# Six fp32 products become eighteen fp32r ones: the feed-forward up projection in high and low parts

## The chip, the cores and the metric

The kernel runs on the 8 cores of one Trainium2 chip in one launch. Two cores share each of the four sequences; both compute the whole of the first two residual blocks, and in the last two blocks each one its half of the rows. The metric is the device time of the slowest core, in microseconds (us). Engines are named as in the profile: PE (matrix products, with PEld for its weight loads), ACT, DVE, POOL (element-wise work and reductions) and SP, which issues the DMAs.

## The reference, cut to what matters

Four residual blocks, each `x + layernorm(f(layernorm(x)))`, on x of 4 x 1024 x 128: a delta-rule attention, a six-layer local transformer, a causal attention and a mixture of 16 experts. The change is in the second, which is the largest part of the time:

```python
for i in range(6):
    x = attn_layer(shift_tokens(x), Wqkv[i], q_scale[i], k_scale[i], Wo[i]) + x
    x = ffn_layer(shift_tokens(x), ln_g[i], ln_b[i], W1[i], b1[i], W2[i], b2[i]) + x

def ffn_layer(x, g, bln, W1, b1, W2, b2):      # x 256 wide per group, W1 128 x 682, W2 341 x 128
    xn = (x - mu) / sqrt(var + 1e-05) * g + bln
    a, gate = split(xn @ W1 + b1, 2, -1)
    return a * gelu(gate) @ W2 + b2
```

The attention has 16 heads of 64 in windows of 32, each looking at itself and the window before.

## The kernel before, in words

Stages a, b, c and d are the four residual blocks. Stage b (`stage_b`) works on S = 48 blocks of 128 tokens, 8 to a layer, six layers; the feed-forward part works on 24 groups f of two blocks (FG = 256 columns), 4 to a layer. Each engine has a list written out by hand: its `pair(k)` (POOL L1236, PE L1454, ACT L1704, DVE L1986) names the steps for two blocks in order, and the loop over `PAIRS` runs it. An engine never leaves its list's order; semaphores alone tie the lists together. The same block stands at another k in each list.

The steps that matter here, with the line of their instruction:

- PE: `qk_proj`, `v_proj` (L1307; weights split in high and low parts, three fp32r products each), `turn_qk` (L1338), `scores` (L1354, 128 small products), `turn_p` (L1368), `pv` (L1386), `out_proj` (L1400), `ff_turn` (L1411), `ff_back` (L1421), `ff_up` (L1440, in three calls n = 0, 1, 2 of two fp32 products each), `ff_down` (L1451).
- ACT: `square` (L1519), `copy_v` (L1530), `copy_k` (L1556), `exps` (L1613), `copy_p` (L1626), `ff_copy` (L1648), `norm_out` (L1664: writes xnT, the normed and turned input of the up projection, from PSUM; once a layer a one-column `ghalf` on L1659 ahead of it), `gelu` (L1676), `exp_table` (L812), `w_high` (L948).
- DVE: `chunk` (L1800 and L1804), `sum_sq` (L1813), `root` (L1851), `masks` (L1871), `maxima` (L1881), `shift_out` (L1891), `residual` (L1922), `gate` (L1970), `ff_residual` (L1982).
- POOL: `add` (L1189), `norm` (L1198), `shift` (L1211), `ff_norm` (L1223), `p_norm` (L1233), `x_low`, and `w_low` (L953), the low part of the next layer's Wqkv.

A group's feed-forward part goes `ff_turn`, `ff_copy`, DVE's moments and `root`, `ff_norm`, `ff_back`, `norm_out`, `ff_up`, `gelu`, `gate`, `ff_down`, `ff_residual`. ACT's part of a pair reads `square(., 0)`, `copy_v`, `copy_p`, `norm_out`, `copy_p`, `square(., 1)`, `exps`, `square(., 2)`, two `gelu`, two `copy_ot`, `square(., 3)`; DVE's reads `shift_out`, `residual`, `sum_sq(., 0)`, `chunk(., 1)` and goes on to `sum_sq(., 3)`, the gates and `ff_residual`. `chunk` and `sum_sq` wait for the `square` of their number.

w1 has two buffers, filled by SP a layer ahead; the keys kT have NK = 4 buffers, and `copy_k(s)` waits for `scores(s - 3)`. While stage b starts, ACT still finishes the last norms of stage a: `rest_of_first` (L1687) is called from points of ACT's list, as `seed_square` of block 1 (`write_x1`, `seeds`, `spread`) and `exps` of block 0 (`write_xn`, L603).

Of the kernel before, what the change touches and what calls it, by code (L numbers as in the profile page):

```python
# [109 lines left out]
def stage_a(nc, sem, banks, XA, zero_ident, ident_dram, x_dram, Wv, Wg, Wb, Wo, x1_dram, own, split):  # L110
# [29 lines left out]
    with ExitStack() as ctx:  # L140
# [62 lines left out]
        def state(c):  # L203
# [14 lines left out]
        vq_ready = sem("a_vq_ready")  # L218
        normed, r_ready, w_turned, wT_ready, turned, xT_ready, projected, v_ready, gb_ready = (
            sem("a_normed"), sem("a_r_ready"), sem("a_w_turned"), sem("a_wT_ready"), sem("a_turned"),  # L220
            sem("a_xT_ready"), sem("a_projected"), sem("a_v_ready"), sem("a_gb_ready"))
        rstd_ready, act_normed = sem("a_rstd_ready"), sem("a_act_normed")
        zp_ready = sem("a_zp_ready")
# [135 lines left out]
        def gpsimd(pool):  # L359
# [18 lines left out]
            pool.wait_ge(vq_ready, 2 * NG)  # L378
# [100 lines left out]
        def scalar(act):  # L479
# [15 lines left out]
            def copy_projected(g):  # L495

                for a in range(2):
                    act.wait_ge(projected, 2 * g + a + 1)
                    x = PV[2 * (g % 2) + a][:, 0:2 * NW].rearrange("p (u n) -> p u n", n=NW)
                    r = slice(4 * g + 2 * a, 4 * g + 2 * a + 2)  # L500
                    act.copy(V[:, r, :], x[:, :, 0:D]).then_inc(v_ready, 1)
                    act.copy(vq[:, r, :, 0:DK], x[:, :, KD:D].rearrange("p u (h j) -> p u h j", j=DK)).then_inc(vq_ready, 1)
                    act.activation(GB[:, r, :], x[:, :, D:NW], ACT.Sigmoid).then_inc(gb_ready, 1)
# [10 lines left out]
            def copy_phi(i):  # L514

                if i >= 2:

                    act.wait_ge(flipped, FLIPS.index(("gates", 1, 0) if i == 2 else ("queries", i - 3, 1)) + 1)
                x = QB[:, i % 2]
                spread_out = lambda t, n: t.rearrange("p h k -> p k h").unsqueeze(3).broadcast_to([P, DK, n, DK])  # L520
                act.wait_ge(p_read, i + 1)
                act.copy(PH[:, i, 0:KD].rearrange("p (h j) -> p h j", j=DK), pr[:, :, 0:DK])
                act.copy(x[:, :, 0:ND, :], spread_out(pr[:, :, DK:HZ], ND)).then_inc(ph_dve, 1)
                act.wait_ge(q_read, i + 1)
                act.copy(PH[:, i, KD:D].rearrange("p (h j) -> p h j", j=DK), prq[:, :, 0:DK])
                act.copy(x[:, :, ND:H, :], spread_out(prq[:, :, DK:HZ], NQ)).then_inc(ph_pool, 1)
# [18 lines left out]
            act.wait_ge(zp_ready, 1)  # L545
# [67 lines left out]
        def vector(dve):  # L613
# [31 lines left out]
            dve.wait_ge(v_ready, 2 * NG)  # L645
# [10 lines left out]
            dve.sem_inc(zp_ready, 1)  # L656
# [248 lines left out]
class ProjectionWeights:  # L905
# [5 lines left out]
    def __init__(self, sb, sem, Wqkv, scales, W1):  # L911
# [10 lines left out]
        self.high_ready, self.low_ready = sem("w_high_ready"), sem("w_low_ready")  # L922

# [33 lines left out]
def stage_b(nc, sem_of, banks, first, XA, identf, Wqkv, Wo, W1, W2, rot_dram, mask_dram, split, vectors_dram, front, small):  # L957
# [24 lines left out]
    NTAB, NK, NV = 4, 4, 4  # L982
# [6 lines left out]
    with ExitStack() as ctx:  # L989
# [40 lines left out]
        xnT = sb("xnT", [P, FG])  # L1030
# [3 lines left out]
        w1 = sb("w1", [P, 2, 2 * FI])  # L1034
# [4 lines left out]
        ff_in = [sem("ff_in%d" % k) for k in range(2)]  # L1039
        w_low_ready, svec_in = split.low_ready, split.svec_in  # L1040
# [23 lines left out]
        FF_LOADS = 6 + len(FK)  # L1064
# [12 lines left out]
        def _(sp):  # L1077
# [6 lines left out]
            def load_out(l, part):  # L1084
# [8 lines left out]
                elif part < 6:  # L1093
                    r = slice((part - 4) * FI, (part - 3) * FI)
                    sp.dma_start(w1[:, k, r], W1[l, :, r]).then_inc(ff_in[k], 16)
# [29 lines left out]
            for s in range(S):  # L1125
                l, m = s // NJ, s // 2 + 6
                later = 1 <= l < DEPTH - 1
                for a in range(2):
# [17 lines left out]
                if s == 1:  # L1146
                    for part in range(8):
                        load_out(1, part)
# [3 lines left out]
        def _(pool):  # L1152
# [137 lines left out]
        def _(pe):  # L1290
# [123 lines left out]
            def ff_back(f):  # L1414
# [4 lines left out]
                take(PS[1], xnT_ready, f + 1)  # L1419
# [9 lines left out]
            def ff_up(f, n):  # L1429
# [77 lines left out]
        def _(act):  # L1507
# [3 lines left out]
            def square(s, c):  # L1511
# [8 lines left out]
                if (s, c) in ((0, 2), (1, 1)):  # L1520
                    rest_of_first("squared block %d" % s)

            def copy_v(s, a):
# [7 lines left out]
                if (s, a) == (0, 1):  # L1531
                    rest_of_first("copied values of block 0")
# [10 lines left out]
            def copy_k(s, h):  # L1543
# [34 lines left out]
            def seed_square(s):  # L1578
# [5 lines left out]
                if s == 1:  # L1584
                    rest_of_first("seeded block 1")
# [21 lines left out]
            def exps(s, h):  # L1607
# [6 lines left out]
                if (s, h) == (0, 0):  # L1614
                    rest_of_first("exponentials of block 0")
# [34 lines left out]
            def norm_out(f):  # L1650
# [36 lines left out]
            def rest_of_first(where):  # L1687
# [7 lines left out]
                elif where == "seeded block 1":  # L1695
# [3 lines left out]
                elif where == "exponentials of block 0":  # L1699
# [79 lines left out]
        def _(dve):  # L1779
# [175 lines left out]

            def tail(f):
# [29 lines left out]
            def pair(k):  # L1986
# [11 lines left out]
                residual(2 * k - 6)  # L1998
                sum_sq(2 * k - 2, 0)
# [348 lines left out]
class ExpertWeights:  # L2348
# [4 lines left out]
    def __init__(self, sb, sem, split, small, W1, W2):  # L2353
# [10 lines left out]
        self.high_ready, self.low_ready = sem("d_w1_high_ready"), sem("d_w1_low_ready")  # L2364
# [24 lines left out]
def stage_d(nc, sem, ln, own, done, X3, Y, identf, experts, x_ready, out_dram):  # L2389
# [9 lines left out]
    with ExitStack() as ctx:  # L2399
# [59 lines left out]
        def _(pe):  # L2459
# [329 lines left out]
```

## Time and profile before

| | us |
|---|---|
| median of 3 runs (lowest, highest) | 1058.6 (1056.1, 1064.2) |
| the profiled execution's own time | 1054.8 |
| its span, slowest core | 1053.0 |
| spans of the eight cores | 1047.4 to 1053.0 |
| stage b, some 150 to 950 us of the span | POOL, DVE and PE each over nine tenths busy |

The span is the time from the first to the last instruction of the slowest core; 1.8 us lie around it. Durations of neighbouring instructions of one engine overlap by 0.1 us or more, so what an instruction costs its engine is the step from its start to the next one's start. A PE that shows as busy is not at its peak, as matmuls are pipelined.

### The profile page before, as it was taken

To read this page: it belongs to the slowest core of one execution; us is meant where nothing else is said; L and a number is where in the kernel's file an instruction comes from. 1 tells how busy PE (TensorE), PEld (TensorE's weight loads), DVE (VectorE), ACT (ScalarE), POOL (GpSimd) and SP (SyncE) were. 2 spreads that over 40 slices of the span, in tenths; PEclk is the share of its full clock that TensorE was granted. 3 is DMA by queue.
4 is the path that set the end of the run, shared out by engine and by line. 5 is a ranking of instruction groups with operands and counts; after the bars stand their busy time and mean duration, and the time that the engine had idled before them with its cause. 6 is when DMAs were issued, how large, how long until landed. Compare 5 with 4: busy or idle time off the path is not lost. (4 is left out here: it accounts for less than half of the span.)

```text
span 1053.0 us, 34348 instructions; the slowest of 8 cores (1047.4 to 1053.0 us)
## 1 busy us (share of the span) xinstructions
PE 858.1 (81%) x13247; PEld 728.4 (69%) x13247; DVE 906.8 (86%) x2292; ACT 757.9 (72%) x1631; POOL 828.4 (79%) x819
## 2 busy tenths in 40 slices
PE   2233124699899999999999999999999899867696
PEld 2133013488788878788878888778888788755596
DVE  8997998799899998899988999889999899646534
ACT  4245233688789978788978988788888799755343
POOL 3985769799999998899999999889999899610010
PEclk9557555899999999999999999999999999988799
DMA  3002100061012122021222112211211121104000
GB/s 83 0 1 71 40 8 21 21 175 41 29 58 63 54 71 76 15 62 58 77 67 63 50 27 71 77 52 58 73 50 46 56 68 37 43 1 110 1 1 11
DMA packets 43005, 52.24 MB, mean 50 GB/s; under 512 B 5918, under 2 KB 29276, under 8 KB 42716
## 3 DMA queue, kind: packets, MB, share of 16 engines
q1 hardware_dynamic: 42844, 50.04, 16.3%
q8 instruction: 107, 1.75, 0.7%
q14 instruction: 54, 0.44, 0.1%
HBM read 24.07 MB, written 0.79 MB: 24 GB/s over the span
## 5 line engine op out<-in xcount | busy, mean ns | idle before, releaser
L1189 POOL TENSOR_TENSOR b_qk<-b_qk,b_m 128x512 f32<-128x512 f32 x192 | 245.8, 1286 | 6.9 <-DVE b_m L1804 6.8
L1198 POOL TENSOR_TENSOR b_qk<-b_qk,b_rn 128x512 f32<-128x512 f32 x192 | 199.4, 1050 | 2.6 <-DVE b_rn L1851 2.6
L1813 DVE TENSOR_REDUCE b_ss<-b_sq 128x8 f32<-128x512 f32 x192 | 128.2, 678 | 9.1 <-ACT b_sq L1519 8.4
L1626 ACT COPY b_PTz<-Z 64x512 f32<-64x512 f32 x192 | 111.3, 580 | 23.9 <-PE Z L1368 22.2
L1338 PE MATMUL Z<-zero_ident,b_qk 128*128 128x128 f32 x768 | 116.5, 280 | 2.6 <-issue 1.4
L1338 PEld LDWEIGHTS Z<-zero_ident,b_qk 128*128 128x128 f32 x768 | 94.4, 144 | 25.1 <-issue 3.9
L1233 POOL TENSOR_TENSOR b_Sm<-b_Sm,b_rinv 128x512 f32<-128x512 f32 x96 | 100.6, 1048 | 7.7 <-DVE b_rinv L1908 7.5
L1386 PE MATMUL PV_PO<-b_PTz,b_VS 128*64 128x64 f32 x1536 | 96.9, 226 | 1.7 <-ACT b_PTz L1626 1.3
L1400 PEld LDWEIGHTS PV_PO<-b_OT,b_wo 128*128 128x128 f32 x768 | 93.1, 192 | 4.9 <-ACT b_OT L1639 1.2
L1400 PE MATMUL PV_PO<-b_OT,b_wo 128*128 128x128 f32 x768 | 93.6, 275 | 1.2 <-ACT b_OT L1639 1.1
L1386 PE MATMUL PV_PO<-b_PTz,b_V 128*64 128x64 f32 x1536 | 93.5, 222 | 0.0
L1519 ACT ACTIVATE b_sq<-PT_PQ 128x512 f32<-128x512 f32 x96 | 56.7, 591 | 49.0 <-PE PT_PQ L1307 48.4
L1386 PEld LDWEIGHTS PV_PO<-b_PTz,b_VS 128*64 128x64 f32 x1536 | 77.8, 137 | 18.4 <-issue 16.2
L1354 PE MATMUL PT_PS<-b_kT,b_qT 64*32 64x64 f32 x3072 | 73.0, 226 | 9.2 <-issue 9.2
L1354 PE MATMUL Z<-b_kT,b_qT 64*32 64x64 f32 x3072 | 72.3, 225 | 9.0 <-issue 7.7
L1386 PEld LDWEIGHTS PV_PO<-b_PTz,b_V 128*64 128x64 f32 x1536 | 78.2, 138 | 0.0
L1354 PEld LDWEIGHTS Z<-b_kT,b_qT 64*32 64x32 f32 x3072 | 63.2, 105 | 17.4 <-issue 13.1
L1800 DVE TENSOR_TENSOR b_qk<-PT_PQ,b_tab 128x512 f32<-128x512 f32 x96 | 65.9, 686 | 8.6 <-issue 4.1
L1211 POOL TENSOR_TENSOR b_Sm<-b_Sm,b_mx 128x512 f32<-128x512 f32 x48 | 50.4, 1049 | 26.3 <-DVE b_mx L1881 25.9
L1800 DVE TENSOR_TENSOR b_qk<-Z,b_tab 128x512 f32<-128x512 f32 x96 | 64.9, 676 | 7.0 <-ACT b_sq L1519 5.0
L1354 PEld LDWEIGHTS PT_PS<-b_kT,b_qT 64*32 64x32 f32 x3072 | 62.1, 105 | 10.0 <-issue 10.0
L1901 DVE TENSOR_REDUCE b_rs<-b_Sm 128x8 f32<-128x512 f32 x96 | 65.1, 678 | 1.7 <-ACT b_Sm L1613 1.4
(377 smaller groups left out, 2757.1 us busy)
## 6 DMA issues: line engine op xcount, KB each, us to landing
b_VS<-b_V SPq DMA_DIRECT2D x96, 192.0 KB, 2.6
raw<-in_L_ffn_Wqkv_dram SPq DMA_DIRECT2D x48, 192.0 KB, 2.8
b_VS<-b_V SPq DMA_DIRECT2D x96, 64.0 KB, 2.5
b_wo<-in_L_ffn_Wo_dram SPq DMA_DIRECT2D x24, 128.0 KB
b_w<-in_L_ffn_W_dram SPq DMA_DIRECT2D x12, 170.5 KB
a_X<-in_L_attn_x_dram SPq DMA_DIRECT2D x2, 512.0 KB, 4.1
b_rot<-in_rot_dram SPq DMA_DIRECT2D x1, 1024.0 KB, 5.0
raw<-in_L_ffn_W_dram SPq DMA_DIRECT2D x4, 256.0 KB, 3.0
```

The lines of the kernel that those rows point to most:

```text
L1189: pool.tensor_tensor(x, x, m2[:, c % 2, :], ALU.add).then_inc(summed, 1)
L1198: pool.tensor_tensor(x, x, rn[:, s % 2, 8 * c:8 * c + 8].unsqueeze(2).broadcast_to([P, 8, DH]), ALU.mult)\
L1233: pool.tensor_tensor(x, x, rinv[:, s % 2, 8 * h:8 * h + 8].unsqueeze(2).broadcast_to([P, 8, HALF]), ALU.mult)\
L1338: mm = pe.transpose(PT[g % 2][:, p * P:(p + 1) * P], qk[:, s % 2, (4 * g + p) * P:(4 * g + p + 1) * P], identf[:, :])
L1354: mm = pe.matmul(PS[a][lo:lo + WIN, P * c + HALF * u:P * c + HALF * u + HALF], qT[r, s % 2, 2 * c + b, WIN * w:WIN * w + WIN], kT[r, 2 * c ...
L1386: mm = pe.matmul(out[:, i], v, PTz[:, a, 2 * h + p // 2, i, p % 2, :, :].rearrange("p u t -> p (u t)"), start=True, stop=True)
L1400: mm = pe.matmul(PO[0][:, 0:P], wo[:, l % 2, p, :], OT[:, p, :], start=(p == 0), stop=(p == NP - 1))
L1519: act.activation(sq[:, c % 2, :], PQ[c % 2][:, :], ACT.Square).then_inc(squared, 1)
L1626: ins = act.copy(PTz[r, h, :, :, :, u, :].rearrange("p c i b t -> p (c i b) t"), PT[h][r, :].rearrange("p (c t) -> p c t", t=WIN))
L1800: dve.tensor_tensor(qk[:, s % 2, c * 512:(c + 1) * 512].rearrange("p (h d) -> p h d", d=DH), src, ctab, ALU.mult)
L1813: dve.tensor_reduce(ss[:, 8 * c:8 * c + 8, 0], sq[:, c % 2, :].rearrange("p (h d) -> p h d", d=DH), AX.X, ALU.add)\
L1901: dve.tensor_reduce(rs[:, 8 * h:8 * h + 8], half_of(s, h), AX.X, ALU.add).then_inc(p_summed, 1)
```

## The change

`ff_up` no longer multiplies in fp32. Each of its six products becomes three fp32r ones: high part of w1 by high part of x, low part of w1 by high part of x, high part of w1 by low part of x. For that:

- w1 has one buffer, and w1h and w1l hold its parts, made once per layer: the high part by ACT (`w1_high`, a copy of 128 x 682; layer 0 in `ff_copy(0)`, the others after the table load of the layer's last group), the low part by POOL (`w1_low`, a subtraction of 128 x 682, ahead of `ff_norm` of the layer's first group). SP loads a layer's w1 once the layer before is split.
- `norm_out` writes xnT rounded to fp32r. Then ACT waits for its own write and makes `rest` = bias - xnT (128 x 256), and DVE's new `ff_low` adds PSUM by scale to it: the low part xnl. `ff_low` stands after `residual` in DVE's list. PE waits for xnl before the third product of `ff_up(f, 0)`.
- kT has 2 buffers (NK = 2), and `copy_k(s)` waits for `scores(s - 1)`.
- In the first blocks ACT does `write_x1`, `seeds` and `spread` after `copy_v(1, 0)` instead of after `seed_square(1)`, and the last `write_xn` after `square(2, 3)` instead of after `exps(0, 0)`.
- Semaphores are saved: stage a drops three (waits that others include, or counts on `p_read`), stage d counts on those of w1.

```diff
--- before.py
+++ after.py
...
@@ -518,7 +515,7 @@
                 spread_out = lambda t, n: t.rearrange("p h k -> p k h").unsqueeze(3).broadcast_to([P, DK, n, DK])
-                act.wait_ge(p_read, i + 1)
+                act.wait_ge(p_read, i + 1 if i < L else L + 2)
                 act.copy(PH[:, i, 0:KD].rearrange("p (h j) -> p h j", j=DK), pr[:, :, 0:DK])
@@ -542,7 +539,7 @@
                         copy_flip(n)
-            act.wait_ge(zp_ready, 1)
+            act.wait_ge(p_read, L + 1)
             z = Zd[:, :].rearrange("p (h c k) -> p h c k", h=ND, k=DK)
@@ -653,7 +649,7 @@
                 step_dve(dve, run, i)
-            dve.sem_inc(zp_ready, 1)
+            dve.sem_inc(p_read, 1)
             for m in DVE_MAPS[0:2]:
@@ -920,6 +916,7 @@
         self.high_ready, self.low_ready = sem("w_high_ready"), sem("w_low_ready")
+        self.w1_high_ready, self.w1_low_ready = sem("w1_high_ready"), sem("w1_low_ready")
@@ -979,7 +976,7 @@
-    NTAB, NK, NV = 4, 4, 4
+    NTAB, NK, NV = 4, 2, 4
@@ -1027,16 +1024,22 @@
         xn = sb("xn", [P, 2, P])
-        xnT = sb("xnT", [P, FG])
+        xnT = sb("xnT", [P, FG], R32)
+        xnl = sb("xnl", [P, FG], R32)
+        rest = sb("rest", [P, FG])
         gg = sb("gg", [P, len(FK), FG])
         wo = sb("wo", [P, 2, NP, D])
-        w1 = sb("w1", [P, 2, 2 * FI])
+        w1 = sb("w1", [P, 2 * FI])
+        w1h = sb("w1h", [P, 2 * FI], R32)
+        w1l = sb("w1l", [P, 2 * FI], R32)
         w2 = sb("w2", [P, 2, len(FK), D])
         ff_in = [sem("ff_in%d" % k) for k in range(2)]
+        w1_in, w1_high_ready, w1_low_ready = sem("w1_in"), split.w1_high_ready, split.w1_low_ready
+        xnl_ready = sem("xnl_ready")
         w_low_ready, svec_in = split.low_ready, split.svec_in
@@ -1061,7 +1064,7 @@
-        FF_LOADS = 6 + len(FK)
+        FF_LOADS = 4 + len(FK)
         PAIRS = range(-7, S // 2 + 10)
@@ -1092,7 +1095,10 @@
                     r = slice((part - 4) * FI, (part - 3) * FI)
-                    sp.dma_start(w1[:, k, r], W1[l, :, r]).then_inc(ff_in[k], 16)
+                    if l >= 1 and part == 4:
+                        sp.wait_ge(w1_low_ready, l)
+                    sp.dma_start(w1[:, r], W1[l, :, r]).then_inc(w1_in, 16)
                 else:
@@ -1133,6 +1139,8 @@
                         load_out(l + 1, 2 * (s % NJ - 4) + a)
+                    if s == 6:
+                        load_out(1, 4 + a)
                 if s == S - 3:
@@ -1144,7 +1152,7 @@
                 if s == 1:
-                    for part in range(8):
+                    for part in (0, 1, 2, 3, 6, 7):
                         load_out(1, part)
@@ -1211,10 +1219,17 @@
+            def w1_low(l):
+                pool.wait_ge(w1_high_ready, l + 1)
+                pool.tensor_tensor(w1l[:, :], w1[:, :], w1h[:, :].bitcast(F32), ALU.subtract).then_inc(w1_low_ready, 1)
             def ff_norm(f):
                     return
+                if f % (NJ // 2) == 0:
+                    w1_low(f // (NJ // 2))
                 s = 2 * f + 5
@@ -1416,7 +1431,7 @@
                 pe.wait_ge(f_normed, f + 1)
-                take(PS[1], xnT_ready, f + 1)
+                take(PS[1], xnl_ready, f + 1)
                 for q in range(2):
@@ -1432,12 +1447,15 @@
                 if n == 0:
-                    pe.wait_ge(ff_in[l % 2], 16 * FF_LOADS * (l // 2 + 1))
-                    pe.wait_ge(xnT_ready, f + 1)
+                    pe.wait_ge(w1_low_ready, l + 1)
+                    pe.wait_ge(xnT_ready, 2 * f + 1)
                 take(PS[n % 2], *((gelued, 3 * f + 2), (gated, 3 * f + 1), (gated, 3 * f + 3))[n])
                     lo = a * FI + c * P
-                    mm = pe.matmul(PS[n % 2][0:FK[c], k * FG:(k + 1) * FG], w1[:, l % 2, lo:lo + FK[c]], xnT[:, :], start=True, stop=True)
+                    for i, (w, x) in enumerate(((w1h, xnT), (w1l, xnT), (w1h, xnl))):
+                        if n == 0 and k == 0 and i == 2:
+                            pe.wait_ge(xnl_ready, f + 1)
+                        mm = pe.matmul(PS[n % 2][0:FK[c], k * FG:(k + 1) * FG], w[:, lo:lo + FK[c]], x[:, :], start=(i == 0), stop=(i == 2))
                 mm.then_inc(up_mm, 1)
@@ -1517,7 +1535,7 @@
                 act.activation(sq[:, c % 2, :], PQ[c % 2][:, :], ACT.Square).then_inc(squared, 1)
-                if (s, c) in ((0, 2), (1, 1)):
+                if (s, c) in ((0, 2), (1, 1), (2, 3)):
                     rest_of_first("squared block %d" % s)
@@ -1528,8 +1546,8 @@
                 act.copy(V[:, s % NV, 8 * a:8 * a + 8, :], PQ[a][:, :].rearrange("p (h d) -> p h d", d=DH)).then_inc(v_copied, 1)
-                if (s, a) == (0, 1):
-                    rest_of_first("copied values of block 0")
+                if (s, a) in ((0, 1), (1, 0)):
+                    rest_of_first("copied values of block %d" % s)
@@ -1547,9 +1565,9 @@
                     act.wait_ge(zeroed, 7)
-                if s >= 3:
-                    act.wait_ge(scored, s - 2)
+                if s >= 1:
+                    act.wait_ge(scored, s)
                 keys = PT[h][:, :].rearrange("p (c t) -> p c t", t=P)
@@ -1581,8 +1599,6 @@
                 act.activation(seed2[:, c], seed[:, c], ACT.Square).then_inc(seeded, 1)
-                if s == 1:
-                    rest_of_first("seeded block 1")
@@ -1611,8 +1627,6 @@
                 act.activation(x, x, ACT.Exp).then_inc(exped, 1)
-                if (s, h) == (0, 0):
-                    rest_of_first("exponentials of block 0")
@@ -1642,6 +1656,8 @@
                     return
+                if f == 0:
+                    w1_high(0)
                 act.wait_ge(f_turned, f + 1)
@@ -1663,6 +1679,9 @@
                                scale=ghalf[:, l % 2:l % 2 + 1]).then_inc(xnT_ready, 1)
+                act.wait_ge(xnT_ready, 2 * f + 1)
+                act.activation(rest[:, :], xnT[:, :].bitcast(F32), ACT.Identity, bias=bcol[:, l:l + 1], scale=-1.0)\
+                   .then_inc(xnT_ready, 1)
@@ -1675,10 +1694,19 @@
+            def w1_high(l):
+                act.wait_ge(w1_in, 32 * (l + 1))
+                if l > 0:
+                    act.wait_ge(up_mm, 3 * NJ // 2 * l)
+                act.copy(w1h[:, :], w1[:, :]).then_inc(w1_high_ready, 1)
             def exp_table(f):
                     load_exp_ln(nc, act)
+                    if (f + 1) % (NJ // 2) == 0 and f < NF - 1:
+                        w1_high((f + 1) // (NJ // 2))
                 if f == AHEAD:
@@ -1692,11 +1720,11 @@
                     first.seeds(act, 2 * NJ - 2)
-                elif where == "seeded block 1":
+                elif where == "copied values of block 1":
                     first.write_x1(act, NJ - 1)
                     first.spread(act, NJ - 2)
-                elif where == "exponentials of block 0":
+                elif where == "squared block 2":
                     first.write_xn(act, NJ - 1)
@@ -1953,6 +1981,17 @@
+            def ff_low(f):
+                if not is_group(f):
+                    return
+                l = 2 * f // NJ
+                dve.wait_ge(xnT_ready, 2 * f + 2)
+                if f > 0:
+                    dve.wait_ge(up_mm, 3 * f)
+                dve.scalar_tensor_tensor(xnl[:, :], PS[1][:, 0:FG], ghalf[:, l % 2:l % 2 + 1], rest[:, :], ALU.mult, ALU.add)\
+                   .then_inc(xnl_ready, 1)
             def tail(f):
@@ -1996,6 +2035,7 @@
                 residual(2 * k - 6)
+                ff_low(k - 4)
                 sum_sq(2 * k - 2, 0)
@@ -2361,7 +2401,7 @@
         self.c_in, self.w_in = small.loaded[1], [sem("d_w_in%d" % k) for k in range(self.NW)]
-        self.high_ready, self.low_ready = sem("d_w1_high_ready"), sem("d_w1_low_ready")
+        self.high_ready, self.low_ready, self.base = split.w1_high_ready, split.w1_low_ready, split.W.shape[0]
@@ -2381,7 +2421,7 @@
             pool.tensor_copy(self.w1h[:, k, :], self.w1[:, k, :]).then_inc(self.high_ready, 1)
-            pool.wait_ge(self.high_ready, k + 1)
+            pool.wait_ge(self.high_ready, self.base + k + 1)
             pool.tensor_tensor(self.w1l[:, k, :], self.w1[:, k, :], self.w1h[:, k, :].bitcast(F32), ALU.subtract)\
@@ -2466,7 +2506,7 @@
             def up(e):
                 if e >= experts.made:
-                    pe.wait_ge(experts.low_ready, e - experts.made + 1)
+                    pe.wait_ge(experts.low_ready, experts.base + e - experts.made + 1)
                 w1h, w1l = experts.high_of(e), experts.low_of(e)
```

## Rows read from the trace of the kernel before

**Rows 1.** the page: busy time of each engine, and the instruction queue's packets

```profile
PE 858.1 (81%) x13247; PEld 728.4 (69%) x13247; DVE 906.8 (86%) x2292; ACT 757.9 (72%) x1631; POOL 828.4 (79%) x819
...
q8 instruction: 107, 1.75, 0.7%
```

**Rows 2.** one pair's busy us (instructions): PE, PEld, DVE, ACT, POOL; clock, DMA share, GB/s

```profile
624.38:653.94 29.56, 29.33 (x523) 25.29 (x522) 28.52 (x64) 26.60 (x56) 29.18 (x29) 1.00 0.24 69
```

**Rows 3.** timeline of ACT: start us, us, line; `norm_out` of groups 9 to 13

```profile
531.69 0.57 ACT L1664 ACTIVATE b_xnT<-PT_PS,b_vectors,b_ghalf 128x256 f32<-128x256 f32 x1
565.00 0.57 ACT L1664 ACTIVATE b_xnT<-PT_PS,b_vectors,b_ghalf 128x256 f32<-128x256 f32 x1
594.56 0.57 ACT L1664 ACTIVATE b_xnT<-PT_PS,b_vectors,b_ghalf 128x256 f32<-128x256 f32 x1
624.12 0.20 ACT L1659 ACTIVATE b_ghalf<-b_vectors 128x1 f32<-128x1 f32 x1
624.35 0.56 ACT L1664 ACTIVATE b_xnT<-PT_PS,b_vectors,b_ghalf 128x256 f32<-128x256 f32 x1
653.92 0.57 ACT L1664 ACTIVATE b_xnT<-PT_PS,b_vectors,b_ghalf 128x256 f32<-128x256 f32 x1
```

**Rows 4.** timeline of ACT, group 8: around `norm_out`; in brackets idle time before, and releaser

```profile
498.62 0.60 ACT L1519 ACTIVATE b_sq<-PT_PQ 128x512 f32<-128x512 f32 x1 [1.70 <-PE PT_PQ L1307]
501.24 0.56 ACT L1664 ACTIVATE b_xnT<-PT_PS,b_vectors,b_ghalf 128x256 f32<-128x256 f32 x1
501.70 1.16 ACT L1626 COPY b_PTz<-Z 64x512 f32<-64x512 f32 x2
```

**Rows 5.** timeline of DVE, the same stretch

```profile
501.23 0.69 DVE L1891 TENSOR_TENSOR b_Sm<-Z,b_mx 128x512 f32<-128x512 f32 x1
503.52 0.69 DVE L1800 TENSOR_TENSOR b_qk<-Z,b_tab 128x512 f32<-128x512 f32 x1 [0.38 <-ACT b_sq L1519]
```

**Rows 6.** timeline of PE, the same stretch

```profile
502.07 1.10 PE L1440 MATMUL Z<-b_xnT,b_w 128*128 128x256 f32 x4
503.96 0.34 PE L1386 MATMUL PV_PO<-b_PTz,b_VS 128*64 128x64 f32 x4
507.69 0.40 PE L1307 MATMUL PT_PQ<-wh,b_xl 128*128 128x512 f32 x1
507.92 1.03 PE L1440 MATMUL Z<-b_xnT,b_w 128*128 128x256 f32 x4
```

**Rows 7.** groups by line and shape: count, busy us, mean ns

```profile
L953 POOL TENSOR_TENSOR b_wl<-raw,b_wh 128x768 fp32r<-128x768 f32 x12 | 22.1, 1840 | 0.0
L1970 DVE SCALAR_TENSOR_TENSOR b_gg<-Z,b_vectors,b_gg 128x256 f32<-128x256 f32 x48 | 20.8, 472 | 0.0
L948 ACT CAST b_wh<-raw 128x768 fp32r<-128x768 f32 x12 | 10.0, 832 | 0.0
L1597 ACT CAST b_xh<-XA 128x256 fp32r<-128x256 f32 x24 | 9.7, 405 | 0.5
```

**Rows 8.** timeline of POOL: `ff_norm` of group 12

```profile
621.36 1.57 POOL L1223 TENSOR_SCALAR b_xn<-b_xr,b_mv,b_rn 128x128 f32<-128x128 f32 x2 [0.18 <-DVE b_rn L1851]
```

**Rows 9.** timeline of PE: first, fourth and last stop of seven inside odd `scores`

```profile
271.53 0.24 PE L1354 MATMUL PT_PS<-b_kT,b_qT 64*32 64x64 f32 x1 [2.24 <-issue]
...
549.28 0.24 PE L1354 MATMUL PT_PS<-b_kT,b_qT 64*32 64x64 f32 x1 [1.87 <-issue]
...
827.75 0.24 PE L1354 MATMUL Z<-b_kT,b_qT 64*32 64x64 f32 x1 [2.49 <-issue]
```

**Rows 10.** timelines of PE, DVE and ACT in the first blocks of the stage

```profile
193.55 0.47 PE L1307 MATMUL PT_PQ<-wh,b_xh 128*128 128x512 f32 x1 [3.20 <-ACT b_V L1530]
195.20 0.69 DVE L1800 TENSOR_TENSOR b_qk<-PT_PQ,b_tab 128x512 f32<-128x512 f32 x1 [2.94 <-issue]
200.54 0.49 ACT L603 ACTIVATE a_xn<-a_X,a_ynmr,a_yrstd 128x128 f32<-128x128 f32 x1 [2.06 <-DVE a_ynmr L694]
201.55 0.69 DVE L1800 TENSOR_TENSOR b_qk<-PT_PQ,b_tab 128x512 f32<-128x512 f32 x1 [1.04 <-ACT b_sq L1519]
```

More of the change, by code:

```diff
@@ L217, in stage_a @@
         p_read, q_read, ph_dve, ph_pool = sem("a_p_read"), sem("a_q_read"), sem("a_ph_dve"), sem("a_ph_pool")
-        vq_ready = sem("a_vq_ready")
-        normed, r_ready, w_turned, wT_ready, turned, xT_ready, projected, v_ready, gb_ready = (
+        normed, r_ready, w_turned, wT_ready, turned, xT_ready, projected, gb_ready = (
             sem("a_normed"), sem("a_r_ready"), sem("a_w_turned"), sem("a_wT_ready"), sem("a_turned"),
-            sem("a_xT_ready"), sem("a_projected"), sem("a_v_ready"), sem("a_gb_ready"))
+            sem("a_xT_ready"), sem("a_projected"), sem("a_gb_ready"))
         rstd_ready, act_normed = sem("a_rstd_ready"), sem("a_act_normed")
-        zp_ready = sem("a_zp_ready")
         gates_ready, zm_act, zm_dve, zm_pool = sem("a_gates_ready"), sem("a_zm_act"), sem("a_zm_dve"), sem("a_zm_pool")
@@ L377, in gpsimd @@
                                         GB[:, r, H + ND:2 * H].unsqueeze(3).broadcast_to([P, 4, NQ, DK]), ALU.mult))
-            pool.wait_ge(vq_ready, 2 * NG)
             pool.wait_ge(zeroed, 1)
@@ L500, in copy_projected @@
                     r = slice(4 * g + 2 * a, 4 * g + 2 * a + 2)
-                    act.copy(V[:, r, :], x[:, :, 0:D]).then_inc(v_ready, 1)
-                    act.copy(vq[:, r, :, 0:DK], x[:, :, KD:D].rearrange("p u (h j) -> p u h j", j=DK)).then_inc(vq_ready, 1)
+                    act.copy(V[:, r, :], x[:, :, 0:D])
+                    act.copy(vq[:, r, :, 0:DK], x[:, :, KD:D].rearrange("p u (h j) -> p u h j", j=DK))
                     act.activation(GB[:, r, :], x[:, :, D:NW], ACT.Sigmoid).then_inc(gb_ready, 1)
@@ L644, in vector @@
                                   rn[:, lo * H:hi * H].unsqueeze(2).broadcast_to([P, n, DK]), ALU.mult).then_inc(r_ready, 1)
-            dve.wait_ge(v_ready, 2 * NG)
             dve.wait_ge(gb_ready, 2 * NG)
```

## The prediction

> **What bounds the kernel now.** I read the page first: DVE is busy for 906.8 of the 1053 us, PE for 858.1 and POOL for 828.4 [rows 1]. Four fifths of the time is stage b, and there the busy time of one pair says more: of 29.56 us PE is busy 29.33, POOL 29.18, DVE 28.52 and ACT only 26.60, at full granted clock [rows 2]. By these shares an instruction on ACT would be free and one less on PE would be a gain. The timelines say otherwise, so I went through them engine by engine.
>
> ACT's part of a pair begins with `square(., 0)`, which waits 1.70 us for PE's `qk_proj`; from there to `copy_p` ACT runs without a gap [rows 4]. DVE, which has the least slack in its later part, does `shift_out` and then waits 0.38 us for ACT's `square(., 1)` ahead of its `chunk` [rows 5]. After `square(., 3)` DVE goes on without idle time to `ff_residual`, on which PE's next odd `scores` waits; these lead to DVE's `shift_out`, PE's `ff_turn` and `qk_proj`, and so back to ACT. So the loop that sets the pair is: ACT from `square(., 0)` to `square(., 3)`, then DVE, then PE, then DVE and PE to the next `square(., 0)`.
>
> A probe of this loop stands in the trace. `norm_out` starts at 565.00, 594.56, 624.35 and 653.92: pairs of 29.56, 29.79 and 29.57 us. The middle one holds the layer's `ghalf`, 0.20 us long and a step of 0.23 ahead of `norm_out` [rows 3]. A quarter of a microsecond on ACT at that place made the pair a quarter longer, and the next pair did not give it back. ACT's 1.70 us of waiting doesn't cover it, since that wait lies ahead of `square(., 0)`, at the other end of the loop.
>
> The other part of stage b's time is stops. The pair from 531.69 to 565.00 took 33.31 us [rows 3]; in it PE stood 1.87 us inside `scores(23)` with nothing to wait for ("issue"). There are seven such stops, of 1.87 to 2.49 us, all in the `scores` of odd blocks [rows 9], and a pair with one is 3.4 us longer on the mean.
>
> **The change part by part.** The sum is made against the profiled execution, 1054.8 us; the median of the three runs is 3.8 higher, which I add at the end. A measurement of this kernel can tell about 1% (10.6 us) from no change.
>
> *PE.* Six fp32 products are recorded as twelve instructions; the calls shown take 1.10 and 1.03 us [rows 6], less some 0.15 of overlap each, so 2.75 us for the three. The new ones are eighteen. A 128x512 fp32r product steps 0.23 us (507.69 to 507.92); I take half of it for 256 columns, 0.115, since fp32 instructions of 64 columns take a third of those of 256 (0.34 and 1.10 us for four) [rows 6]. That is 2.07 us, a gain of 0.68 per group (a loss of 1.4 if 256 columns cost as much as 512). But of `ff_up(0)` the third product has to wait for xnl. `norm_out` begins at 501.24 [rows 4]; `rest` and `ff_low` put xnl at about 502.95, while PE, starting at 502.07 when `shift_out` has left the bank [rows 5, 6], is there at 502.30: it waits about 0.65. The gain of the group is eaten at its first product. What is left takes place off the loop: `pv` at 503.96 waits for ACT's `copy_p`, 0.8 us after `ff_up(0)` was done [rows 6]. I cost PE at nothing, and the end it could move to is the first rival.
>
> *A, `rest` on ACT.* It stands between `norm_out` and `copy_p`, in the loop. Today `copy_p` starts 0.46 after `norm_out` [rows 4], by overlap. With a wait for ACT's own write `norm_out` runs to its end, 0.57, and 0.03 for the wait; `rest`, of the same shape, steps 0.48, less 0.11 of overlap already in the 0.46 that goes: 0.57 + 0.03 + 0.48 - 0.11 - 0.46 = 0.51. Bounds: 0.43 if `rest` costs like the 0.405 us cast of 128x256 in SBUF [rows 7], 0.60 if like `norm_out` itself. 21 of the 24 groups lie in steady pairs: **+10.7** (9.1 to 12.6; 0 if ACT's idle time covers it, a rival). DVE's `ff_low` (like the 0.47 us `scalar_tensor_tensor` of 128x256 [rows 7], a step of 0.40) falls ahead of the `chunk` that waits 0.38 now and would wait 0.38 + 0.51: hidden. Without that wait it would cost 21 x 0.4 = 8.4.
>
> *B, `w1_low` on POOL.* 682 columns of the form that takes 1.840 us with 768: 1.63 us, six times [rows 7]. It stands ahead of `ff_norm`, where POOL waits 0.18 [rows 8]; with the 0.51 by which the pair is later anyway POOL comes 0.94 late to `ff_norm`, then to `ff_back` and `norm_out`. `norm_out` has some margin behind `ff_back`, since ACT comes to it later, and `rest` and PE's new wait for xnl make that no smaller. Behind `ff_norm` in POOL's list stand the shifts and norms of the next block. I take 0.4 for four of the layers, **+1.5** (0 to 6 x 1.63 = 9.8).
>
> *C, `w1_high` on ACT.* 682 of 768 columns of 0.832 us: 0.74, a step of 0.64, five times (layer 0's falls in the start) [rows 7], behind the gelus and so in ACT's part of the loop; I take 0.4 each, as ACT's small gaps behind it give the rest back: **+2.0** (0 to 5 x 0.64 = 3.2).
>
> *D, the last norms of stage a.* PE's `qk_proj` of block 2 waits 3.20 us for `copy_v`, which stands in ACT's list behind the moved norms and `spread` of stage a; DVE's `chunk` of that block starts at 195.20 after 2.94 idle. With `copy_v` first it starts about 1.8 earlier, since DVE is free at 192.26 and PE's products take what is left. At 200.54 ACT waits 2.06 for DVE in `write_xn`, and `square` behind it costs DVE 1.04 at 201.55 [rows 10]; that goes too, and the moved norms then run in ACT's later gaps. Together at most 2.8, but the norms' results are also wanted by the first blocks' own work: **-2.5** (-3.2 to 0).
>
> *E, the stops.* The instruction queue brought 107 packets, 1.75 MB, so 16,384 bytes each [rows 1]; counted over PE's records a packet's end lies every 256 instructions, and all seven stops fall on one. A pair has 1080 instructions of PE, so the ends move by 56 in the list from pair to pair, and a stop comes when an end falls into the first quarter of an odd `scores`, which issues faster than the rest. The change adds 6 products and 6 weight loads: 1092, and ends move by 68. The stretch that stops is then met every 256/68 = 3.8 pairs instead of 4.6, but never twice in a row, as now at the pairs of blocks 31 and 33. I count five or six for seven, depending on the start, and take one less: **-3.4** (-10 to +7: three less or two more).
>
> The Trainium skill ("Runtime: NRT & Kernel Launch", section "Instruction fetch mechanics") says of a 16 KiB boundary that its crossing is "mostly hidden". This trace disagrees with it for the fast run of small products, with stops of 1.87 to 2.49 us, and agrees for the other ends.
>
> *F, the last groups.* No other work covers `rest` and `ff_low` there: **+0.5** (0 to 1).
>
> *At nothing.* `copy_k(s)` now waits for `scores(s - 1)`; in PE's list that stands ahead of the `turn_qk` for which `copy_k` waits anyway. Were it not so, ACT would stand for a whole `scores`, 1.5 us. SP's new wait for `w1_low` stands ahead of loads three groups early, and SP has nothing urgent behind it. The semaphores saved in stages a and d drop waits that another wait implies.
>
> Sum: 10.7 + 1.5 + 2.0 - 2.5 - 3.4 + 0.5 = +8.8, so 1063.6 for a profiled execution and **1067.4 us** against the median.
>
> **The rivals.**
>
> 1. *PE is the bound.* For it: 29.33 of 29.56 busy [rows 2]. Against it: `ghalf` cost its full step though PE didn't get longer [rows 3]. If 0.6 of the 0.68 per group counts and ACT's `rest` does not, -0.6 x 21 - 2.5 = -15.1: 1043.5. It decides where PE's wait for xnl stays under 0.1 us.
> 2. *Nothing covers the additions.* POOL has 0.18 us of slack in a pair [rows 8], so `w1_low` could count whole. 12.6 + 9.8 + 3.2 - 2.5 + 1 = +24.1, with unchanged stops: 1082.7.
> 3. *ACT's idle time covers `rest`.* For it: 2.96 us of a pair idle [rows 2]. Against it again `ghalf`. 8.8 - 10.7 = -1.9: 1056.7.
> 4. *The stops don't get fewer.* E is 0: +12.2, 1070.8. The phase at the start of stage b depends on counts in stage a that the change touches too. The skill's rule above, by which the ends of packets would cost little wherever they fall, would give the same time.
>
> **How the numbers follow.** The forecast 0.51, rivals 0.11, 0.13, 0.13 and 0.12. The terms' bounds put the forecast alone at about 1060 to 1081 (root of the squares of the single bounds). The range reaches to the third rival less its own spread, 1053, and to the second, 1083; it leaves out the first rival and some 0.07 of tails. Faster by over 1% (under 1048.0): nearly all of rival 1 and a hundredth each of two others, 0.12. Slower (over 1069.2): rival 2, over half of rival 4, and two fifths of the forecast, 0.41. Within 1%: 0.47.
>
> **What would show it.** In the profile after, clean pairs should be 30.1 us, with `norm_out` to `copy_p` about 1 us apart instead of 0.46, `chunk(., 1)` still on the end of ACT's `square`, and a wait of some 0.65 us at PE's third product. Pairs that begin a layer should be half a microsecond longer at most. PE's stops should number five or six. Clean pairs at 29.0 would make PE the bound and my loop wrong; at 29.56, ACT's part of it is wrong; layer pairs longer by over 1.5 us would mean that POOL has no cover; and a stage b that starts no earlier would mean that D is.

## The result and the profile after

The kernel after is slower by 1.1%: the ratio of its undisturbed runs to those of before is 1.0114 (95% interval 1.0071 to 1.0157), with single times of 1068.4 (the profiled one) and 1070.7 us; its other two runs, 1099.1 and 1105.1 us, were disturbed on one die and are left out. The page of after, first engines, then the instruction queue (packets, MB):

```profile
PE 860.8 (81%) x13391; PEld 737.8 (69%) x13391; DVE 916.5 (86%) x2316; ACT 773.3 (73%) x1661; POOL 838.2 (79%) x825
...
q8 instruction: 108, 1.77, 0.7%
```

Against [rows 1] PE has 144 products more and is no less busy; ACT and DVE have 15 and 10 us more. A clean pair in the windows of after (columns as in [rows 2]), and ACT's timeline over two of them:

```profile
282.95:313.06 30.11, 29.40 (x530) 25.65 (x529) 29.12 (x66) 27.14 (x57) 29.46 (x29) 1.00 0.21 62
```

```profile
282.92 0.57 ACT L1680 ACTIVATE b_xnT<-PT_PS,b_vectors,b_ghalf 128x256 fp32r<-128x256 f32 x1
...
310.65 0.60 ACT L1537 ACTIVATE b_sq<-PT_PQ 128x512 f32<-128x512 f32 x1 [1.71 <-PE PT_PQ L1322]
...
313.02 0.56 ACT L1680 ACTIVATE b_xnT<-PT_PS,b_vectors,b_ghalf 128x256 fp32r<-128x256 f32 x1
313.62 0.51 ACT L1683 ACTIVATE b_rest<-b_xnT,b_vectors 128x256 f32<-128x256 f32 x1
314.04 0.56 ACT L1640 COPY b_PTz<-Z 64x512 f32<-64x512 f32 x1
```

From `norm_out` to `norm_out` it is 30.10 us (29.56 in [rows 3]); `copy_p` follows `norm_out` by 1.02 instead of 0.46 [rows 4], and ACT's wait ahead of `square(., 0)` is 1.71 as it was 1.70. DVE and PE in the same pair, where [rows 5, 6] stood before:

```profile
313.25 0.69 DVE L1919 TENSOR_TENSOR b_Sm<-Z,b_mx 128x512 f32<-128x512 f32 x1
313.86 0.58 DVE L1950 TENSOR_TENSOR b_XB<-PV_PO,XA 64x128 f32<-64x128 f32 x2
314.48 0.48 DVE L1992 SCALAR_TENSOR_TENSOR b_xnl<-PT_PS,b_ghalf,b_rest 128x256 fp32r<-128x256 f32 x1
...
315.85 0.69 DVE L1828 TENSOR_TENSOR b_qk<-Z,b_tab 128x512 f32<-128x512 f32 x1 [0.30 <-ACT b_sq L1537]
```

```profile
314.29 0.28 PE L1458 MATMUL Z<-b_xnT,b_w1l 128*128 128x256 f32 x1
315.02 0.39 PE L1458 MATMUL Z<-b_xnl,b_w1h 128*128 128x256 f32 x1 [0.45 <-DVE b_xnl L1992]
315.24 0.28 PE L1458 MATMUL Z<-b_xnT,b_w1h 128*128 128x256 f32 x1
315.36 0.28 PE L1458 MATMUL Z<-b_xnT,b_w1l 128*128 128x256 f32 x1
```

An fp32r product of 256 columns steps 0.12 us (315.24 to 315.36), and the third one waits 0.45 for `ff_low`. DVE still waits for ACT's `square`, now 0.30.

A pair that begins a layer and has no stop takes 31.47 us. On ACT, POOL and PE it shows:

```profile
846.49 0.57 ACT L1680 ACTIVATE b_xnT<-PT_PS,b_vectors,b_ghalf 128x256 fp32r<-128x256 f32 x1
856.52 0.76 ACT L1702 CAST b_w1h<-b_w 128x682 fp32r<-128x682 f32 x1
877.19 0.20 ACT L1675 ACTIVATE b_ghalf<-b_vectors 128x1 f32<-128x1 f32 x1
877.96 0.57 ACT L1680 ACTIVATE b_xnT<-PT_PS,b_vectors,b_ghalf 128x256 fp32r<-128x256 f32 x1 [0.57 <-ACT b_ghalf L1675]
```

```profile
874.17 1.66 POOL L1225 TENSOR_TENSOR b_w1l<-b_w,b_w1h 128x682 fp32r<-128x682 f32 x1
875.82 1.57 POOL L1238 TENSOR_SCALAR b_xn<-b_xr,b_mv,b_rn 128x128 f32<-128x128 f32 x2
```

```profile
877.44 0.44 PE L1436 MATMUL PT_PS<-zero_ident,b_xn 128*128 128x128 f32 x2 [1.09 <-POOL b_xn L1238]
```

`ff_norm` has lost its wait of 0.18 [rows 8], PE's `ff_back` stands 1.09 us for it, and `norm_out` 0.57 behind `ghalf`. The wait is put down to ACT's own `ghalf`, which had long ended: what came last is `ff_back`.

The whole, as the mean of the eight cores of the two profiled executions, read from `norm_out` in each core's ACT timeline (in brackets the term of the prediction):

| part of the span, us | before | after | difference | forecast |
|---|---|---|---|---|
| to `norm_out` of group 0 | 253.95 | 251.42 | -2.5 | -2.5 (D) |
| the next twenty pairs | 614.18 | 622.20 | +8.0 | +10.8 (A, B, C, E) |
| the last three steps | 66.16 | 69.62 | +3.5 | |
| from `norm_out` of group 23 to the end | 116.64 | 118.46 | +1.8 | +0.5 (F, with the line above) |
| span | 1050.93 | 1061.71 | +10.8 | +8.8 |

The slowest core moved from 1053.0 to 1066.6, by 13.6. Before, it was the one core with seven stops in odd `scores` (the others had six); after, the two slowest have five and the others three or four. Besides these, PE of after stands once on every core, for 1.65 to 2.25 us, inside `turn_p` (L1383), which it did on no core before; on the slowest core:

```profile
362.28 0.60 PE L1383 MATMUL Z<-zero_ident,b_Sm 128*128 128x128 f32 x4 [2.21 <-issue]
```

Of the 3.5 us of the last three steps 0.56 is the twenty-first pair (29.46 instead of 28.90) and 2.78 the very last step (18.08 instead of 15.30).

### The profile page after: what moved, and what is told of

Same layout as the page of the kernel before. It is cut to its first block and busy times, and to the rows that moved or that the text cites. A ratio compares the mean times of both kernels' runs of the same rounds, so it can differ in the third digit from the quotient of the medians.

```text
span 1066.6 us, 34727 instructions; the slowest of 8 cores (1058.0 to 1066.6 us)
## 1 busy us (share of the span) xinstructions
PE 860.8 (81%) x13391; PEld 737.8 (69%) x13391; DVE 916.5 (86%) x2316; ACT 773.3 (73%) x1661; POOL 838.2 (79%) x825
```

## The experiments

Each changes the kernel after, but for the last two. Clean pairs are read from `norm_out` to `norm_out` in ACT's timeline.

**1. `rest` alone taken out** (the counts that others wait for on `xnT_ready` change with it).

```diff
+                if f == 0:
                     act.wait_ge(xnT_ready, 2 * f + 1)
                     act.activation(rest[:, :], xnT[:, :].bitcast(F32), ACT.Identity, bias=bcol[:, l:l + 1], scale=-1.0)
```

> The kernel after, with ACT's `rest` made for the first group alone; the others add the first group's, so the bias and the high part are missing from the low part. Theory A (ACT's part of the loop sets the pair, and `rest` costs its step there): clean pairs fall from 30.11 us to 29.56-29.60, twenty of them make 11, and the time comes to 1057-1060. Rival (PE's eighteen products and its wait for xnl set the pair): with xnl half a microsecond earlier PE's wait of 0.45 goes and clean pairs fall below 29.4, as twelve fp32 instructions have become eighteen shorter ones. Rival (ACT's idle time hides `rest`): clean pairs stay at 30.1.

Clean pairs came to 29.95, the ratio to the kernel before to 1.0081 (1.0064 to 1.0097). My number for theory A, 29.56 to 29.60, failed: 0.55 went on and 0.38 of it stayed. ACT, PE and DVE of a clean pair of this run:

```profile
317.14 0.57 ACT L1680 ACTIVATE b_xnT<-PT_PS,b_vectors,b_ghalf 128x256 fp32r<-128x256 f32 x1
317.61 1.16 ACT L1640 COPY b_PTz<-Z 64x512 f32<-64x512 f32 x2
318.80 0.60 ACT L1537 ACTIVATE b_sq<-Z 128x512 f32<-128x512 f32 x1
...
324.67 0.59 ACT L1548 COPY b_V<-PT_PQ 128x512 f32<-128x512 f32 x1 [0.19 <-PE PT_PQ L1322]
```

```profile
319.13 0.39 PE L1458 MATMUL Z<-b_xnl,b_w1h 128*128 128x256 f32 x1 [0.45 <-DVE b_xnl L1993]
```

```profile
318.59 0.48 DVE L1993 SCALAR_TENSOR_TENSOR b_xnl<-PT_PS,b_ghalf,b_rest 128x256 fp32r<-128x256 f32 x1
318.99 0.68 DVE L1842 TENSOR_REDUCE b_ss<-b_sq 128x8 f32<-128x512 f32 x1
319.58 0.68 DVE L1829 TENSOR_TENSOR b_qk<-Z,b_tab 128x512 f32<-128x512 f32 x1
...
328.43 0.58 DVE L1951 TENSOR_TENSOR b_XB<-PV_PO,XA 64x128 f32<-64x128 f32 x2
```

ACT has its old step of 0.47, but with `ff_low`'s 0.40 ahead of it DVE now comes to `chunk` (319.58) after `square(., 1)` has ended (319.40): `chunk` starts with no wait. And PE still stands 0.45 for xnl, is later with `v_proj`, and ACT's `copy_v` waits 0.19 for that; behind it in ACT's list stand the seeds of the norms, on which DVE waits. The same two steps of DVE in run 5, where neither `rest` nor `ff_low` stands and `norm_out` is at 314.89:

```profile
317.18 0.69 DVE L1829 TENSOR_TENSOR b_qk<-Z,b_tab 128x512 f32<-128x512 f32 x1
...
325.80 0.58 DVE L1951 TENSOR_TENSOR b_XB<-PV_PO,XA 64x128 f32<-64x128 f32 x2
```

Counted from `norm_out`, DVE is 0.15 late at `chunk` and 0.38 at the step behind the seeds. So `ff_low` has a way of its own to a longer pair. That what is added behind the seeds comes from PE's wait is read from the order of these lines; no run takes that wait alone out.

**2. The third product left out** (`for i, (w, x) in enumerate(((w1h, xnT), (w1l, xnT)))`, without PE's wait for xnl).

> The kernel after, with the third product of each six (high part of w1 by xnl) left out; xnl is still made, but PE no longer waits for it at its third product, and has six products less, some 0.7 us, in a pair. Theory A (ACT's part of the loop): clean pairs stay at 30.1 us within 0.1; the time moves by stops alone, as a pair has twelve instructions of PE less. Rival (PE sets the pair): clean pairs fall by 0.45 to 1.1, to 29.0-29.7.

Clean pairs stayed at 30.11 (315.60 to 345.70 and its neighbours). PE does not set the pair.

**3. The splits of w1, one at a time** (in `w1_low`, or in `w1_high`):

```diff
+                r = slice(0, 2 * FI if l == 0 else 1)
-                act.copy(w1h[:, :], w1[:, :]).then_inc(w1_high_ready, 1)
+                act.copy(w1h[:, r], w1[:, r]).then_inc(w1_high_ready, 1)
```

> The kernel after, with `w1_low` cut to one column from the second layer on (the low part of w1 then stays the first layer's). Theory (POOL comes late to `ff_norm` by most of the 1.65 us): the last pair that begins a layer, 31.47 us without a stop in it, falls by about 1.1, to 30.35 (30.11 and `ghalf`'s 0.24), the five of them to some 5.5 less in all, and ACT's `w1_high`, which stays, is worth nothing. Rival (the price of these pairs is ACT's `w1_high`, 0.74 us): that pair stays above 31.1.

> The kernel after, with `w1_high` cut to one column from the second layer on (the high part of w1 then stays the first layer's), `w1_low` left whole. By the prediction's term C the five pairs lose 0.4 each, 2.0 in all. Rival (POOL is what is late in these pairs, and ACT waits for it anyway): the last pair that begins a layer stays at 31.4-31.5 us, and the time within 1 us apart from stops.

The last layer pair fell from 31.47 to 30.93 without `w1_low` and to 30.90 without `w1_high`. So `w1_low` costs 0.54 and `w1_high` 0.57, with 0.24 for `ghalf` together the 1.36 over a clean pair. Both expectations that gave one of them all, and mine of 1.1 for `w1_low`, were wrong.

**4. `ff_low` alone taken out**, `rest` kept (`if f > 0: return` in `ff_low`; PE waits for the first xnl only).

> The kernel after, with ACT's `rest` kept and DVE's `ff_low` made for the first group alone, so the low part stays the first group's and PE doesn't wait for it. Without `rest` clean pairs came to 29.92-29.96 only. Theory (`rest` on ACT and `ff_low` on DVE lie beside each other, and each alone holds the loop: ACT 0.55, DVE 0.37-0.40): clean pairs stay at 30.1 within 0.05. Rival (DVE's list is what sets the pair and `rest` counts only as far as it delays `ff_low`): they fall to 29.6-29.7.

Clean pairs 30.11 (283.83, 313.95, 344.06). With `rest` there, `ff_low` and PE's wait for it cost nothing.

**5. Neither.**

> The kernel after, with both `rest` and `ff_low` made for the first group alone; the low part is then the first group's, and PE doesn't wait for it, but has its eighteen fp32r products. Theory (ACT's `rest` and DVE's `ff_low` lie side by side, and PE's gain has no taker): clean pairs come back to 29.56 us, exactly the kernel before's, though PE has 0.68 us less to do. Rival (PE's gain counts once nothing else is added): they fall below 29.4.

```profile
285.33 0.56 ACT L1680 ACTIVATE b_xnT<-PT_PS,b_vectors,b_ghalf 128x256 fp32r<-128x256 f32 x1
314.89 0.56 ACT L1680 ACTIVATE b_xnT<-PT_PS,b_vectors,b_ghalf 128x256 fp32r<-128x256 f32 x1
344.46 0.56 ACT L1680 ACTIVATE b_xnT<-PT_PS,b_vectors,b_ghalf 128x256 fp32r<-128x256 f32 x1
```

29.56 and 29.57: the kernel before's pair to the hundredth, with eighteen products in fp32r instead of twelve instructions in fp32. Runs 1, 4 and 5 together: `rest` alone 0.55, `ff_low` alone 0.38, both 0.55, and PE's gain nothing. This run keeps the two key buffers and the single w1 buffer too, so these cost nothing in a clean pair, as the prediction had it.

**6. The old start** (`write_x1`, `seeds` and `spread` behind `seed_square(1)`, the last `write_xn` behind `exps(0, 0)`).

> The kernel after, with the last norms of stage a back at their old places in ACT's list (behind `seed_square(1)` and `exps(0, 0)`). Term D of the prediction, -2.5 us: `norm_out` of group 0, at 250.0 to 252.8 us of the span in the kernels with the new places, goes back to 253.3-254.5, and the pairs behind it stay at 30.1. Rival (the start is given back, as the first pairs wait for the norms anyway): group 0 stays within half a microsecond of 251.4-252.8.

`norm_out` of group 0 stands at 253.85 on the mean of the cores (252.7 to 255.7), against 251.42 after and 253.95 before. D is 2.4. It comes about as foreseen: in after DVE's `chunk` of block 2 starts at 193.45, after 1.25 us idle, where it was 195.20 and 2.94 [rows 10].

```profile
193.45 0.69 DVE L1828 TENSOR_TENSOR b_qk<-PT_PQ,b_tab 128x512 f32<-128x512 f32 x1 [1.25 <-issue]
```

**7. The tail.**

```diff
@@ residual(s)
-                if s == S - 2:
-                    front.begin(dve, 1, 0)
@@ ff_low(f), at its end
+                if f == NF - 2:
+                    front.begin(dve, 1, 0)
```

> The kernel after, with `ff_low(22)` ahead of the first statistics of stage c in DVE's list instead of behind them. Theory (in the last groups PE waits 1.70 us for xnl behind these statistics, and its granted clock falls with that): the last step, from `norm_out(22)` to `norm_out(23)`, falls from 16.8-18.3 us by 1.5 or more, PE's products behind it step 0.12 instead of 0.21, and the whole by 2 to 4. Rival (the tail is longer by the eighteen products and the later stages' own spread): the step stays at 16.8 or more.

The last step fell from 18.08 to 14.84 on the mean (15.30 before), the span of the slowest core to 1060.1. First DVE, PE and the windows of after, then DVE, PE and a window of this run:

```profile
931.14 0.89 DVE L769 BATCH_NORM_STATS2 ln_st<-PT_PQ 128x6 f32<-128x128 f32 x4 [2.68 <-PE PT_PQ L848]
...
932.48 0.17 DVE L775 TENSOR_SCALAR ln_var<-ln_mv 128x4 f32<-128x4 f32 x1
932.56 0.48 DVE L1992 SCALAR_TENSOR_TENSOR b_xnl<-PT_PS,b_ghalf,b_rest 128x256 fp32r<-128x256 f32 x1
```

```profile
933.10 0.39 PE L1458 MATMUL Z<-b_xnl,b_w1h 128*128 128x256 f32 x1 [1.70 <-DVE b_xnl L1992]
...
933.98 0.41 PE L1458 MATMUL PT_PS<-b_xnl,b_w1h 128*85 128x256 f32 x1
934.20 0.41 PE L1458 MATMUL PT_PS<-b_xnT,b_w1h 128*85 128x256 f32 x1
```

```profile
929.50:933.00 3.50, 1.90 (x17) 1.69 (x16) 1.79 (x10) 3.40 (x5) 0.00 (x0) 1.00 0.00 0
933.00:937.00 4.00, 3.90 (x48) 3.61 (x50) 0.05 (x1) 0.85 (x3) 0.00 (x0) 0.60 0.00 0
```

```profile
927.71 0.48 DVE L1990 SCALAR_TENSOR_TENSOR b_xnl<-PT_PS,b_ghalf,b_rest 128x256 fp32r<-128x256 f32 x1 [2.18 <-ACT b_rest L1683]
928.21 0.89 DVE L769 BATCH_NORM_STATS2 ln_st<-PT_PQ 128x6 f32<-128x128 f32 x4
```

```profile
928.47 0.28 PE L1458 MATMUL Z<-b_xnT,b_w1h 128*128 128x256 f32 x1
928.59 0.28 PE L1458 MATMUL Z<-b_xnT,b_w1l 128*128 128x256 f32 x1
```

```profile
930.00:934.00 4.00, 4.00 (x80) 3.93 (x75) 1.25 (x3) 3.62 (x7) 0.00 (x0) 1.00 0.02 4
```

In after, `ff_low(22)` stands in DVE's list behind stage c's first statistics, which wait 2.68 us for PE; PE then waits 1.70 us for xnl, and the granted clock of the next four microseconds is 0.60, a mean between its two levels (2.4 and 1.2 GHz) with most of it at the lower: products step 0.22 instead of 0.12. With `ff_low` first PE's wait is gone, and over these microseconds the granted clock stays at 1.00.

All eight cores of after have the wait of 1.70, but only seven have the fall behind it. On core 0 the clock stays at the upper level until 947.2, and its last step takes 16.9 us where the seven take 18.1 to 18.4:

```profile
931.54:948.40 16.86, 10.32 (x123) 9.02 (x122) 8.21 (x36) 8.67 (x18) 1.57 (x2) 0.97 0.00 1
```

So of the 3.2 us some 2 are the wait and what follows from it, and the clock adds 1.2 to 1.5 where it falls.

The 1.8 behind `norm_out` of group 23 is not touched (118.82 in this run). Without `ff_low` (run 4) that part is 116.31 and without `rest` (run 1) 116.79, as it was before (116.64). It goes with PE's granted clock in the 20 us behind `norm_out` of group 23: on the mean of the cores that is 0.71 before, 0.54 after, 0.51 in this run, 0.59 in run 1 and 0.70 in run 4. The slowest core of before, then of after:

```profile
938.46:958.46 20.00, 15.09 (x54) 10.59 (x54) 10.38 (x50) 9.85 (x23) 0.00 (x0) 0.72 0.44 118
```

```profile
947.61:967.61 20.00, 15.58 (x53) 12.38 (x54) 9.21 (x43) 9.37 (x20) 0.00 (x0) 0.50 0.32 86
```

What makes the clock differ there was not tried. The two kernels of run 9, which have the tail of before, spread from 115.32 to 117.04 in this part, so some of the 1.8 may be no more than spread.

**8. The stops moved.** Forty waits on a count long reached, ahead of PE's `qk_proj(2, 1)`.

> The kernel after, with forty waits on a count long reached put into PE's list ahead of `qk_proj(2, 1)`, where PE waits anyway. Theory (stops fall where a packet's end meets the odd `scores`): counted over core 1's records, the stops of more than 1 us in `scores` leave blocks 13, 27 and 35 and come at 11, 19, 25, 33 and 41; pairs that begin a layer without one show 31.4-31.5 us. Rival (they come with what begins a layer, as the loads or splits of w1): they stay at 13, 19, 27, 35 and 41.

Counted over PE's records, waits included, all 49 stops of over 1 us in `scores` of before, all 29 of after and all 22 here begin at a record whose number leaves 188 when divided by 256; the eight in `turn_p` of after leave 187. In after those in `scores` are in blocks 19, 27 and 41 on seven or eight cores (5, 13 and 35 on few); here in 19 and 33 on all, 11 on three, 41 on two, 27 on one. Forty waits moved the records by 20 only, which is why block 25 stayed free and 19 kept its stop; that 41 stopped on two cores only, the count doesn't explain. In `turn_p` this run has no stop; it has three of 1.02 to 1.31 us in the projections, at 188. Layer pairs without a stop show 31.44 to 31.50 as foreseen. Four stops of this run on its slowest core:

```profile
362.60 0.24 PE L1372 MATMUL PT_PS<-b_kT,b_qT 64*32 64x64 f32 x1 [1.91 <-issue]
488.15 0.24 PE L1372 MATMUL PT_PS<-b_kT,b_qT 64*32 64x64 f32 x1 [2.51 <-issue]
704.64 0.30 PE L1372 MATMUL PT_PS<-b_kT,b_qT 64*32 64x64 f32 x2 [2.41 <-issue]
830.32 0.24 PE L1372 MATMUL Z<-b_kT,b_qT 64*32 64x64 f32 x1 [2.22 <-issue]
```

**9. Two versions that are faster than both, by a little.** The kernel before with the new start alone, and that with eight waits ahead of `qk_proj(2, 1)`.

> The kernel before, with nothing but the new places of stage a's last norms in ACT's list (term D). Theory: group 0's `norm_out` comes 2.4 us earlier on the mean of the cores, nothing gives it back, and the time is 2 to 3 us under the kernel before, a ratio of 0.9975. Rival (the stops' spread over the cores swallows it): ratio between 0.999 and 1.001.

> The kernel of the run before this one, with eight waits on a count long reached ahead of PE's `qk_proj(2, 1)`, which moves every end of a packet eight instructions up in the list of stage b. By the blocks at which stops fell so far, ends met odd `scores` in seven pairs of the kernel before; moved by eight, five, and two more pairs lose about one us each. Theory: 2 to 4 us under that run on the slowest core. Rival (the number of stops doesn't hang on the phase in this way): the same time within 1 us.

Ratios to the kernel before: 0.9970 (0.9959 to 0.9982) and 0.9951 (0.9931 to 0.9972). The first is term D by itself, 251.73 at `norm_out` of group 0 on the mean. In the second the records moved by four, not eight; the profile has five stops on six cores and six on two, where the first had six on all. That the second is the faster of the two is likely by its stops, but their intervals overlap.

## Why the prediction was right, and where it was not

The loop through ACT was right: clean pairs of 30.1 us were forecast, and run 5 against run 4 gives `rest` 0.55 where A said 0.51 (11.0 for twenty pairs; 10.7 was forecast for 21). The first rival (PE as the bound) fell in run 2, the second (nothing covers the additions) in run 3, where `w1_low` counts 0.54 of its 1.66, and the third (ACT's idle time covers `rest`) in run 5. The fourth, that the stops don't get fewer, had 1070.8, and 1.0114 times the median of 1058.6 is 1070.7; but the stops did get fewer, so that its number was met is chance. D measured 2.5, as forecast. The wait at PE's third product, forecast at 0.65, is 0.45.

Four steps missed.

- In A, "hidden" held only beside `rest`: `ff_low` costs 0.38 a pair alone, 0.15 through DVE's list and the rest, as far as the lines of run 1 show it, by PE's wait, which reaches DVE again through `copy_v` and the seeds. I had priced the cover's loss (0.4) for the wrong reason, DVE's list alone.
- B and C were mis-sized: 0.54 and 0.57 for each of five layers, 2.7 and 2.8 instead of 1.5 and 2.0. The forecast that layer pairs would be half a microsecond longer at most failed by them (it is 1.36), and it did not follow from B's and C's own 0.4 each either. On POOL a third of `w1_low`'s 1.66 reaches the pair: `ff_back` stands 1.09 for it, and `norm_out` 0.57. On ACT the small gaps that were to give back over a third of `w1_high`'s step of 0.64 gave back about a tenth.
- E, -3.4, was mis-sized in both its factors. Against twenty pairs without a stop (29.56 each before, 29.79 where a layer begins; 30.11 and 31.47 after) the twenty pairs took 21.8 us a core more before and 13.2 more after, so E came to -8.6. Stops of over 1 us, those in `turn_p` counted, fell from 6.1 to 4.6 a core, by 1.5 and not by one, and their standing time from 12.9 to 9.3 us. And a pair that holds one is longer by 2.5 us on the mean, where it was 3.4; why it is less was not tried. That stops lie in odd `scores` alone held before; after, 8 of 37 lie in `turn_p`. Run 8 shows that the place in the list moves them. The Trainium skill ("Runtime: NRT & Kernel Launch", section "Instruction fetch mechanics") has the crossing of a 16 KiB boundary "mostly hidden": by count the trace agrees, as four to six of 108 packets show in after's stage b, but PE stands 1.05 to 2.56 us at each of those.
- F, +0.5 (0 to 1), was the step that failed in kind: the tail took +5.3, of which 0.6 is A's in the twenty-first pair. I had looked at `ff_low`'s place in a full pair, and not at what else DVE's list holds in the last ones. 3.2 of it is that one order (run 7); without it the last step is 0.5 shorter than before. The 1.8 at the end goes with a lower granted clock, and its cause stays open.

So the sum, 8.8, came near the mean's 10.8 and the 12 us of the ratio (0.0114 of 1058.6) by luck: E missed by 5 to one side, and F by 4, B and C by 2 and A by 1 to the other.

## What to carry to other kernels

A faster engine buys nothing where another's list closes the loop: take the gain out alone, as in run 5, before paying for its making. Where two additions lie beside each other, undoing one shows only the difference between them, so take out each and both. A step put into a list that also serves the last groups has to be looked up there as well: what it is queued behind is another thing than in a full pair.

## What the hardware showed that was not expected

- Waits on counts long reached moved PE's records by half their number (40 by 20, 8 by 4), and that alone moved stops of 1.9 to 2.5 us from one block to another.
- Such a stop is not bound to the run of small products in `scores`: after, every core has one of 1.65 to 2.25 us in `turn_p`, at record 187 of 256, where those in `scores` begin at 188.
- After a wait of 1.70 us PE's granted clock was 0.60 for some four microseconds on the slowest core, and the products' step went from 0.12 to 0.22 us; without the wait it stayed at 1.00. On one of eight cores the same wait brought no fall, and there the step was 1.2 to 1.5 us shorter.
